# Last three stages of a fused attention and feed-forward kernel: from pairs of batches, one stage at a time, to streams of single batches

**Trace summary.** How to read it: one execution, slowest core, us unless ns; L and a number is a source line. 1 busy time by engine, 2 the same in 40 slices (tenths; PEclk the granted TensorE clock), 3 DMA queues, 4 the chain that set the end, 5 groups by cost and what they waited for, 6 DMA issues and landing times.

```text
span 1632.6 us, 20595 instructions
## 1 busy us (share of the span) xinstructions
PE 1257.7 (77%) x7707; PEld 819.9 (50%) x7707; DVE 1122.9 (69%) x2355; ACT 788.5 (48%) x1291; POOL 245.4 (15%) x237
## 2 busy tenths in 40 slices
PE   2578888886445369999998579989989989857671
PEld 1244454543224334444444237677677677845550
DVE  5887777772879766666666977867867866144557
ACT  1156665664323149999998123433433433333330
POOL 3611112100012100000000121101111111010620
PEclk9999999998557569999999779999999999987895
DMA  6000000000000023334341000000000000000200
GB/s 195 1 1 1 1 1 1 1 1 1 1 1 0 10 71 150 141 136 148 128 148 62 1 1 1 1 1 1 1 1 1 1 1 1 1 1 1 91 14 26
DMA packets 29277, 54.87 MB, mean 34 GB/s; under 512 B 3597, under 2 KB 21306, under 8 KB 25082
## 3 DMA queue, kind: packets, MB, share of 16 engines
q1 hardware_dynamic: 29178, 53.56, 9.7%
HBM read 52.21 MB, written 1.31 MB: 33 GB/s over the span
## 4 chain that ended last, share of the span: by engine, by line
PE 58%; DVE 25%; issue 6%; ACT 5%; POOL 4%; SPq 0%; DMA 0%; POOLq 0%; DVEq 0%; ACTq 0%
PE psum L1922 10%; PE psum L1461 7%; DVE l_QA L544 5%; PE psum L1448 3%; PE psum L1450 3%; PE psum L1449 3%; PE psum L1903 3%; PE psum L1904 2%; PE psum L861 2%; PE psum L1870 2%; PE psum L1883 2%; PE psum L1859 2%; PE psum L1860 2%; DVE st L361 2%; POOL rstd L376 2%
## 5 line engine op out<-in xcount | busy, mean ns | idle before, releaser
L376 POOL TENSOR_TENSOR rstd<-ve,mhalf 128x2 f32<-128x2 f32 (+3 forms) x52 | 50.3, 966 | 1129.8 <-DVE ve L367 1129.8
L1807 ACT ACTIVATE l_PT<-psum 128x512 f32<-128x512 f32 x192 | 112.3, 596 | 191.7 <-PE psum L1904 189.4
L544 DVE TENSOR_REDUCE l_QA<-psum 128x1 f16<-128x512 f32 x256 | 167.8, 687 | 41.6 <-PE psum L787 40.9
L1922 PEld LDWEIGHTS psum<-l_V,l_PT 128*128 128x128 f32 x1536 | 182.4, 192 | 17.1 <-issue 10.0
L1922 PE MATMUL psum<-l_V,l_PT 128*128 128x65 f32 x1536 | 184.2, 271 | 0.0
L666 ACT ACTIVATE l_PT<-psum 128x1024 f32<-128x1024 f32 x128 | 130.8, 1029 | 65.7 <-PE psum L845 64.8
L1685 DVE TENSOR_REDUCE l_nm<-psum 128x1 f32<-128x768 f32 x128 | 118.4, 953 | 47.0 <-PE psum L1884 44.8
L1538 DVE SCALAR_TENSOR_TENSOR e_a<-e_v,e_cg 128x512 f32<-128x512 f32 x128 | 88.6, 692 | 83.6 <-ACT e_v L1504 83.5
L787 PE MATMUL psum<-l_KT,l_QT 128*128 128x512 f16 x256 | 102.3, 403 | 46.3 <-DVE l_QA L544 40.8
L1461 PE MATMUL psum<-e_a,e_wT 128*128 128x512 f32 x258 | 131.6, 592 | 0.0
L1903 PE MATMUL psum<-l_QHH,l_KHL 128*128 128x256 f16 x384 | 94.6, 276 | 18.6 <-ACT l_PT L1807 15.9
(11 more groups left out here) (389 smaller groups left out, 2478.4 us busy)
## 6 DMA issues: line engine op xcount, KB each, us to landing
e_C<-comb_rows SPq DMA_DIRECT2D x32, 1024.0 KB, 4.6
e_wn<-in_L_ffn_w SPq DMA_DIRECT2D x33, 128.0 KB, 2.0
l_m<-in_mask_Bx1xSxS_if SPq DMA_DIRECT2D x8, 512.0 KB, 3.8
e_wn<-in_L_ffn_w SPq DMA_DIRECT2D x33, 64.0 KB, 2.0
padb<-in_mask_BxS_ik SPq DMA_DIRECT2D x1, 1024.0 KB
out<-X SPq DMA_DIRECT2D x2, 512.0 KB, 3.2
X<-in_x SPq DMA_DIRECT2D x1, 896.0 KB, 11.3
Wkv<-in_L_xattn_Wkv SPq DMA_DIRECT2D x1, 512.0 KB
```

Source lines behind the costliest of these rows:

```text
L544: dve.tensor_reduce(QA[:, u, n % QT, n // QT, NEGMAX:NEGMAX + 1], bk(4 + n % 2), AX.X, ALU.max, negate=True).then_inc(S["l0_max"], 1)
L1807: act.activation(PT2[:, h % 2, 2 * k:2 * k + 2, :], bk(n % 2).rearrange("p (k q) -> p k q", q=SQ), ACT.Exp).then_inc(S["l2_P"], 1)
L1922: ins = pe.matmul(bk(2 + c % 2)[:, at:at + HD2 + 1], PT2[:, h % 2, t, j * P:(j + 1) * P], V2[:, u, t, h, :], start=(t == 0), stop=(t == KB ...
```

**Timings so far.**

| | us |
|---|---|
| median of 3 runs | 1634.9 |
| lowest and highest | 1634.59 to 1637.4 |
| profiled execution, its own time | 1634.4 |
| its span | 1632.6 |
| f2, from its first statistics to its last addition | 1434.05 to 1512.44 of the span |
| l3, likewise | 1512.47 to 1587.81 |
| f3, to the end | 1587.83 to 1632.6 |

**Computes.**

```python
def norm(x): return (x - mean(x)) * rsqrt(var(x) + 1e-5)      # over the last axis
# f2: ternary weights W_fc (512x128), W_proj (128x512)
h = layernorm(gelu(norm(x) @ W_fc.T), ln_w, ln_b)
x = x + h @ W_proj.T
# l3: one head of 128 over a context of 512, mask (256x512) per batch
q = norm(x) @ Wq.T;  k = ctx @ Wk.T;  v = ctx @ Wv.T
p = softmax(where(mask == 0, -1e20, q @ k.T) / sqrt(128))
x = x + (p @ v) @ Wo.T + bo
# f3: tokens and weight rounded to fp8 (e4m3), then one product
x = x + bf16(dequant(fp8(norm(x) / s) @ fp8(kernel / s_k)) + bias)
```

**Modification.** The functions of f2, l3 and f3 become one function for each engine (`tail_sync`, `tail_gpsimd`, `tail_vector`, `tail_scalar`, `tail_tensor`), which go through single batches n = 0 to 7 in a staggered order: on TensorE, for one, the scores of batch n stand before the attention of batch n-1. A PSUM bank belongs to a step instead of a batch: bank 0 holds transposed tokens, banks 1 and 2 the hidden values of f2 or the queries and values of l3, 3 and 4 the transposed hidden values or the scores, 5 the result of f2, 5 and 6 the transposed probabilities, 7 the result of l3; f3 uses 4, 6 and 7 as before. SBUF tiles are doubled by the parity of n, and all of the three stages' tiles are held at once. Waits for semaphores stand where a bank or tile is written again.

In l3 the mask addition and the row maximum become one `tensor_tensor_reduce` for each 128x512 tile, which stores the negated sum and its minimum, and the exponential gets scale -1. The context is read by TensorE straight from `ctxT`; GpSimd's copy `l3_cT` goes. Mask loads begin at the start of f2, and two of the mask conversions stand in f2 on GpSimd. The first half of f3 is normalised and rounded by VectorE within the last three turns of l3 (`quantise(0, part)`).

```diff
-        def l3_vector(dve):
-            def turn(own, i, last=False):
-
-                if not last:
-                    pair_moments(dve, own, i + 1)
-                for u in range(2):
-                    dve.wait_ge(S["l3_S"], 2 * i + u + 1)
-                    dve.wait_ge(S["l3_mb"], 2 * i + u + 1)
-                    own.step(dve, dve.tensor_tensor(s3[:, u], bk(4 * u, 2), mb3[:, u], ALU.add))
-                    dve.tensor_reduce(nm3[:, u], s3[:, u], AX.X, ALU.max, negate=True).then_inc(S["l3_nm"], 1)
...
-                for u in range(2):
-                    act.wait_ge(S["l3_nm"], 2 * i + u + 1)
-                    for j in range(QT):
-                        ins = act.activation(p3[:, u, j, :], s3[:, u, j, :], ACT.Exp, bias=nm3[:, u, j:j + 1], accum_out=sum3[:, u, j:j + 1])
-                    ins.then_inc(S["l3_p"], 1)
...
+        def tail_sync(sp):
+            sp.wait_ge(S["x"], 4 * B)
+            for n in range(B):
+                if n >= 2:
+                    sp.wait_ge(S["l3_mb"], n - 1)
+                sp.dma_start(m3[:, n % 2], mask_d[n, 0]).then_inc(S[f"l3_m{n % 2}"], 16)
+        def tail_gpsimd(pool):
+            def first_norm(count, n):
+                at = 2 * (n % 2)
+                pool.wait_ge(S["ve"], count + n + 1)
+                rsqrt(pool, rstd[:, at:at + QT], ve[:, at:at + QT]).then_inc(S["rstd"], 1)
+            def second_norm(n):
+                at = 4 + 2 * (n % 2)
+                pool.wait_ge(S["f2_ve2"], n + 1)
+                rsqrt(pool, rstd[:, at:at + QT], ve[:, at:at + QT]).then_inc(S["f2_rstd2"], 1)
+            def mask(n):
+                pool.wait_ge(S[f"l3_m{n % 2}"], 16 * (n // 2 + 1))
+                if n >= 2:
+                    pool.wait_ge(S["l3_nm"], n - 1)
+                pool.tensor_scalar(mb3[:, n % 2], m3[:, n % 2], 0.0, NEGS, ALU.is_equal, ALU.mult).then_inc(S["l3_mb"], 1)
+            for n in range(3):
+                first_norm(5 * B, n)
+            for n in range(B):
+                second_norm(n)
+                if n + 3 < B:
+                    first_norm(5 * B, n + 3)
+                if n in (2, 4):
+                    mask(n // 2 - 1)
+                if n >= 6:
+                    first_norm(6 * B, n - 6)
+            first_norm(6 * B, 2)
+            first_norm(6 * B, 3)
+            for n in range(B):
+                if n + 4 < B:
+                    first_norm(6 * B, n + 4)
+                if n + 2 < B:
+                    mask(n + 2)
+            for i in range(B // G1):
+                four_rsqrt(pool, i, 7 * B)
...
+            def tokens(count, n, dst):
+                at = 2 * (n % 2)
+                dve.wait_ge(S["rstd"], count + n + 1)
+                if n >= 2:
+                    dve.wait_ge(S["xt"], count - 3 * B + n - 1)
+                normalise(dve, xtiles(n), dst[:, n % 2], at=at).then_inc(S["xn"], 1)
...
+            def maxima(n):
+                u = n % 2
+                dve.wait_ge(S["l3_mb"], n + 1)
+                if n >= 2:
+                    dve.wait_ge(S["l3_p"], n - 1)
+                dve.wait_ge(S["l3_S"], n + 1)
+                for j in range(QT):
+                    ins = dve.tensor_tensor_reduce(s3[:, u, j, :], bk(3 + j), mb3[:, u, j, :],
+                                                   -1.0, 3e38, ALU.add, ALU.min, nm3[:, u, j:j + 1])
+                ins.then_inc(S["l3_nm"], 1)
...
+            moments(0)
+            moments(1)
+            tokens(5 * B, 0, f2_xn)
+            tokens(5 * B, 1, f2_xn)
+            moments(2)
+            for n in range(B):
+                hidden_moments(n)
+                if n + 2 < B:
+                    tokens(5 * B, n + 2, f2_xn)
+                if n == 7:
+                    tokens(6 * B, 0, l3_xn)
+                hidden_tokens(n)
+                if n >= 2:
+                    add2(n - 2)
+                if n + 3 < B:
+                    moments(n + 3)
+                if n >= 6:
+                    dve.wait_ge(S["x"], 4 * B + n - 5)
+                    moments(n - 6)
+            add2(6)
+            tokens(6 * B, 1, l3_xn)
+            moments(2)
+            tokens(6 * B, 2, l3_xn)
+            moments(3)
+            add2(7)
+            dve.wait_ge(S["x"], 5 * B)
+            def quantise(i, part):
+                if part == 0:
+                    dve.wait_ge(S["x"], 6 * B if i else 5 * B + G1)
+                    stats(dve, own, xtiles4(i)).then_inc(S["ve"], G1)
+                elif part == 1:
+                    dve.wait_ge(S["rstd"], G1 * i + 7 * B + G1)
+                    own.step(dve, normalise(dve, xtiles4(i), xb3))
+                else:
+                    own.step(dve, dve.tensor_scalar(xv3[:], xb3[:], sc8i[:, 0:1], None, ALU.mult))
+                    round8(dve, own, xv3[:], xp3[:], xq3[:, i]).then_inc(S["xq"], 1)
+                    dve.wait_ge(S["xq"], B + i + 1)
+            for n in range(B):
+                maxima(n)
+                if n + 3 < B:
+                    tokens(6 * B, n + 3, l3_xn)
+                if n + 4 < B:
+                    moments(n + 4)
+                if n >= 1:
+                    add3(n - 1)
+                if n in (5, 6, 7):
+                    quantise(0, n - 5)
+            add3(B - 1)
+            for part in range(3):
+                quantise(1, part)
...
+            def exponential(n):
+                u = n % 2
+                act.wait_ge(S["l3_nm"], n + 1)
+                if n >= 2:
+                    act.wait_ge(S["x"], 5 * B + n - 1)
+                for j in range(QT):
+                    ins = act.activation(p3[:, u, j, :], s3[:, u, j, :], ACT.Exp, scale=-1.0, bias=nm3[:, u, j:j + 1],
+                                         accum_out=sum3[:, u, j:j + 1])
+                ins.then_inc(S["l3_p"], 1)
...
+            act.preload_act_table(ACT.Gelu)
+            act.wait_ge(S["x"], 4 * B)
+            tokens2(0)
+            for n in range(B):
+                hidden(n)
+                if n + 1 < B:
+                    tokens2(n + 1)
+                if n >= 1:
+                    hidden_t(n - 1)
+            act.preload_act_table(ACT.Exp)
+            tokens3(0)
+            hidden_t(B - 1)
+            queries(0)
+            tokens3(1)
+            values(0)
+            for n in range(B):
+                if n >= 1:
+                    transposed(n - 1)
+                exponential(n)
+                if n + 2 < B:
+                    tokens3(n + 2)
+                if n + 1 < B:
+                    queries(n + 1)
+                    values(n + 1)
+            transposed(B - 1)
...
+            def scores(n):
+                pe.wait_ge(S["l3_qT"], n + 1)
+                if n >= 1:
+                    pe.wait_ge(S["l3_nm"], n)
+                else:
+                    pe.wait_ge(S["hT"], 2 * B)
+                for j in range(QT):
+                    ins = pe.matmul(bk(3 + j), q3T[:, n % 2, j * P:(j + 1) * P], ctxT[:, n * SK:(n + 1) * SK], start=True, stop=True)
+                ins.then_inc(S["l3_S"], 1)
...
+            def transposes(n):
+                pe.wait_ge(S["l3_p"], n + 1)
+                if n >= 1:
+                    pe.wait_ge(S["l3_pT"], n)
+                else:
+                    pe.wait_ge(S["x"], 5 * B)
+                for t in range(KT):
+                    for j in range(QT):
+                        ins = pe.transpose(psum[:, 5 + t // 2, (t % 2) * SQ + j * P:(t % 2) * SQ + (j + 1) * P],
+                                           p3[:, n % 2, j, t * P:(t + 1) * P], ident[:])
+                ins.then_inc(S["l3_pt"], 1)
...
+            pe.wait_ge(S["x"], 4 * B)
+            flip2(0)
+            for n in range(B):
+                hidden(n)
+                if n + 1 < B:
+                    flip2(n + 1)
+                if n >= 2:
+                    project2(n - 2)
+                if n >= 1:
+                    flip_hidden(n - 1)
+            flip3(0)
+            project2(B - 2)
+            queries(0)
+            flip_hidden(B - 1)
+            flip3(1)
+            values(0)
+            project2(B - 1)
+            for n in range(B):
+                scores(n)
+                if n + 2 < B:
+                    flip3(n + 2)
+                if n >= 1:
+                    attend(n - 1)
+                if n + 1 < B:
+                    queries(n + 1)
+                    values(n + 1)
+                transposes(n)
+            attend(B - 1)
+            pe.wait_ge(S["x"], 6 * B)
...
```

More of the change, by code:

```diff
@@ L1975, in build @@
         l2.close()
[L1979 to L1984, removed]
-        wfT, wpT = ternT["L2_ffn_W_fc"], ternT["L2_ffn_W_proj"]
-        def f2_gpsimd(pool):
-            def turn(i, last=False):
-                if not last:
-                    pair_rsqrt(pool, i + 1, 5 * B)
-                for u in range(2):
[L1992 to L1999, removed]
@@ L2001, in build @@
-        F2_BASE = L0_OWN + (F0_OWN + L1_OWN) * (B // 2) + E1_OWN * (B // G1) + L2_OWN
-        F2_OWN = 2 + 2 * 2
```

(233 more changed lines are left out.)

103 lines of the change are left out of this document (removed).

**Estimate beforehand.** A batch was to cost little more than its busiest engine, TensorE. From 1434, adding 59, 51, 11, 1.2, 16.7 and 11.4 gave 1584 (1586 as a time), plus 3 for waits: 1589 us, 8 in 10 between 1577 and 1605.

**Outcome.** Change in run time: -3.0%.

| | before | changed |
|---|---|---|
| median, us | 1634.74 (4 runs) | 1585.45 (4 runs) |
| lowest and highest | 1631.67 to 1637.4 | 1579.22 to 1589.6 |
| profiled execution, its own time | 1634.4 | 1588.06 |
| its span | 1632.6 | 1586.2 |
| ratio of the times, 95% interval | | 0.9697 (0.9677 to 0.9718) |

A forecast was written before the change was run, and what follows sets the result against it.

The forecast's parts named there:

- A batch costs little more than its busiest engine.: In f2 and l3, batch n+1 runs under batch n, so TensorE sets the pace: 5.8 us in f2, 6.9 in l3.
- 59 us: f2: 8 batches at 5.8 us make 46, after a start of 7.5 and before an end of 5.5; 78 before.
- 6.9 us for a batch of l3: l3: TensorE's 46.26 us over 6.6 batches is 7.0 at a clock of 0.94, taken as 6.9.
- 51 us: l3, first scores to last maximum: 1.7 + 7 x 6.9 + 1.4 us.
- The fused operation: l3 on VectorE: mask addition and maximum, 1.23 + 1.22 us, become one pass of about 1.35 us.
- f3: After l3's last maximum: 11 us of first-half rounding, 1.2 last addition, 16.7 second half, end 11.4.
- The sum: From f2's start at 1434 to the end at 1584 of the span, 1586 us as a time, plus 3 for waits.
- The way to slower: f2 and l3: crossed waits line engines up, fused operation takes several passes; 10.5 us a batch, about 1643 us; slower 0.04.

**Why the prediction was right, and which of its terms was off.**

The main cause of the gain is the overlap of batches by the staggered order, in which each engine takes up the next batch before the last one is finished. The stretch from f2's start to the first scores of l3 fell from 88.8 to 59.8 us, and l3's pace from 8.4 to 5.92 us a batch (from first scores to first scores), with TensorE busy 96% of l3. With the stagger of l3 alone taken back the kernel took 1609.9 us, with that of f2 alone taken back 1649.8, for 1585.5 with both and 1634.7 before. In both cases the stage was then slower than in the kernel before, although all the rest of the change stood. Two smaller parts were tried too: the early first half of f3 is worth about 10 us, and the fused operation 8.6 in the staggered kernel. These prices do not add up to the gain, as each was taken from the whole. What the dropped context copy brings by itself was not tried.

- **"A batch costs little more than its busiest engine."** Right for l3: a batch takes the 5.92 us that TensorE needs for it, and with 0.9 us of products added to TensorE each full turn took 0.9 us longer. But a second bound is level with it: the loop scores, maximum, exponential, transposes takes 5.91 us in the first turn. For f2 the size was right and the reason not, which is luck. The forecast had 59 us, from a batch at 5.8 us of TensorE; measured were 59.8, namely 8.5 until the first gelu ended, seven turns of 5.7 on average, and 11.6 from the last gelu to the first scores. But TensorE was busy only 81% of f2, and its pace is a loop through four engines, 10.8 us for two batches late in the stage, which includes a wait of the product for the addition that frees its single bank. One of the seven turns took 9.2 us, since GpSimd did a mask conversion of 3.65 us before the root that the chain needed.
- **The step that missed: 6.9 us for a batch of l3.** This term was mis-sized. From the first scores to the last maximum 51 us were forecast and 44.6 measured, since a batch took 5.92. The 6.9 came from 7.0 us of TensorE a batch in the old profile, which was too high for two reasons. TensorE's 46.26 us between 1527 and 1588 were divided by 6.6 batches (61 us at 9.2 each), but that stretch holds three turns of two batches and the transposes and attention of another two, 6.9 batches of TensorE's work. And one of its turns ran at a granted clock of 0.82, as its row beside the next one shows:

```profile
1536.02:1554.80 18.78, 15.37 (x82) 12.59 (x81) 9.55 (x25) 7.60 (x16) 9.61 (x5) 0.82 0.29 85
1554.80:1570.71 15.91, 12.51 (x82) 9.73 (x81) 9.55 (x25) 7.60 (x16) 9.61 (x5) 1.00 0.00 0
```

The turn at full clock has 12.51 us of TensorE for two batches, 6.3 each, and in the new l3 the clock was 1.00 throughout. With that row the term would have been off by 0.4 and not by 1.0. It is the sum of scores 1.73, transposes 1.06, attention 1.80, values 0.89, queries 0.56 and tokens 0.23; in the new order the transposes take 0.87 and the queries 0.43.
- **The fused operation.** It was forecast as one pass and 1.35 us for a batch; it is two operations of 0.69, and 1.31 us from the first start to the second minimum. In the sum it stood only as the last maximum, since TensorE was taken to be the bound anyway. That was incomplete: with addition and maximum apart in the changed kernel a batch takes 7.03 us, 8.6 us in all, because the loop scores, maximum, exponential, transposes then sets the pace. Alone in the kernel before, the fusion gave 5.9 us in the profile, of which 4.7 are its own and 1.3 the clock (ratio 0.9968, 0.9947 to 0.9988).
- **f3.** Right: 11 us of rounding before the last addition (measured 11.4 from the last maximum), 1.2 for that addition (1.3), 16.7 for the second half (16.65) and 11.4 for the end (11.5). With both halves put back behind l3 the three stages took 9.8 us longer, so that the early first half is worth about 10 of its 16.6 us; the rest delays l3's last addition.
- **The sum.** From f2's start the forecast had 150 us and 3 for waits between engines; measured were 145.2. The 8 us too many met 6.9 us by which f2 began later in this profile than in the old one, through nothing that the change touches. So it is luck that the profiled execution's 1588 us lie so close to the forecast 1589; the median of 1585.5 is 3.5 below it.
- **The way to slower.** The forecast feared that the waits of the crossed streams would line the engines up again, at 10.5 us a batch in both stages. They did not: a batch takes 5.7 us in f2 and 5.92 in l3. What lined-up engines cost is seen where f2's stagger was taken back: 14.7 us a batch, of which about 3 are the clock (product and transposes 3.78 and 1.98 us for 2.02 and about 1.0), and a kernel slower than before at a ratio of 1.0088 (1.0054 to 1.0122).

**What to carry to other kernels.**

Where each engine is busy for a third to three quarters of the time, put step k of batch n beside step k+1 of batch n-1 on the in-order engine that has most to do. Here each step was also given its own bank; what that alone is worth was not tried. Then count two things for each batch: the work of the busiest engine at full clock, and the longest loop through all engines that one batch must pass before the next may start the same step. The larger is the pace. In l3 the two are level, 5.92 and 5.91 us, and lengthening either lengthened the turn in full: 6.81 us with 0.9 more on TensorE, 7.03 with 1.1 more on VectorE. So shortening an operation of a slack engine pays where it lies in the leading loop; that it stops paying beyond the level point follows from the count and was not run. And in f2 no engine leads: there the orders of all engines, GpSimd's small roots too, make the loop.

**What the runs showed of the hardware.**

TensorE's clock followed how tightly its work was packed. In f2 the mean granted clock was 0.96 in the stream, 0.81 in pairs and 0.67 with single batches one after the other; the same 16 matmuls of f2's second product took 2.02 us in the first and 3.78 in the last. The two levels are 2.4 and 1.2 GHz. The Trainium skill (TensorE: Matmul & The Clock Gate, Part 1) says that the throttled state is the default and activity releases it, which these rows agree with: what a wait costs on TensorE is more than its length.

The same clock has a part in the 6.9 us by which the tail (the three stages) began late in the profile of the changed kernel. An earlier stage, unchanged, begins its products at 596.25 us in the kernel before and at 600.26 in the changed kernel. So 4.0 us are there before this stage. Part of them is the clock too: in a stage ahead of it one group of 32 matmuls lasts 1.97 us in the kernel before (at 390.06) and 3.55 in the changed kernel (at 392.48). The rest of the 4.0 was not followed.

The other 2.9 us go with a longer slow start of that stage's products, first in the kernel before, then in the changed kernel:

```profile
600.92 2.82 PE psum L1454 x6
```

```profile
604.93 5.42 PE psum L1454 x6
```

Over the eight profiles of this study the tail begins between 1433.0 and 1441.0 us. From the first product of that stage to the tail it is 837.6 to 837.8 us in six of them, and 840.7 and 840.5 in the two whose six matmuls take 5.4 us (the changed kernel, and its copy with the value products twice). In both profiles above TensorE is then busy throughout: in the 40 us from 600 it gets through 152 matmuls at a mean granted clock of 0.99 in the kernel before, and 125 at 0.82 in the changed one; in the next 40 us both are at 1.00. A row at fixed times shows the later start and the slower one together: with l3's stagger taken back it has 0.90, yet that stage lost nothing, it only began at 600.43. Why the clock rises at different times in one program was not tried.
